# Q and K scores in a Performer layer: 128-row stacked matmuls replaced by 64-row matmuls on two row groups

## The edit

The parts now lie in `k_part0` / `q_part0` (high) and `k_part1` / `q_part1` (low), each head in its own 64 partitions. One instruction of ScalarE and one of VectorE write a block's 128 partitions. A score is three matmuls of 64 rows, and the matmuls of the pair's two heads, in partitions 0 to 63 and 64 to 127, alternate.

```diff
-        kS = [at(f"k_stacked{j}", [P, NH // 2, N], f32r, region) for j, region in enumerate("qk")]
-        qS = [at(f"q_stacked{j}", [P, NH // 2, N], f32r, "slots", 8 * KB + 32 * KB * j) for j in range(2)]
+        kS = [at(f"k_part{j}", [P, NH // 2, N], f32r, region) for j, region in enumerate("qk")]
+        qS = [at(f"q_part{j}", [P, NH // 2, N], f32r, "slots", 8 * KB + 32 * KB * j) for j in range(2)]
...
                     for n in range(2):
-                        for j in range(2):
-                            for i in range(2):
+                        for part_, i in ((0, 0), (0, 1), (1, 0)):
+                            for j in range(2):
+                                head = slice(DH * j, DH * (j + 1))
                                 last = nc.tensor.matmul(banks[j][:, M * n:M * (n + 1)],
-                                                        source[j][:, pair, nodes(2 * s + n)], proj_r[i][:],
-                                                        start=i == 0, stop=i == 1)
-                            if n == 1:
-                                last.then_inc(full, 1)
+                                                        source[part_][head, pair, nodes(2 * s + n)], proj_r[i][head, :],
+                                                        start=(part_, i) == (0, 0), stop=part_ == 1)
+                                if n == 1 and part_ == 1:
+                                    last.then_inc(full, 1)
...
-                    for j in range(2):
-                        head = slice(DH * j, DH * (j + 1))
-                        last = nc.scalar.activation(dest[j][head, m, half(h)], psA[head, i % BANKS, :],
-                                                    ACT.Identity, bias=bias[head, :])
-                    last.then_inc(hi_ready, 1)
+                    nc.scalar.activation(dest[0][:, m, half(h)], psA[:, i % BANKS, :], ACT.Identity,
+                                         bias=bias).then_inc(hi_ready, 1)
...
-                    for j in range(2):
-                        head, other = (slice(DH * x, DH * (x + 1)) for x in (j, 1 - j))
-                        last = nc.vector.scalar_tensor_tensor(out=dest[j][other, m, half(h)], in0=psA[head, i % BANKS, :],
-                                                              scalar=col_sb[head, column:column + 1],
-                                                              in1=dest[j][head, m, half(h)].bitcast(f32),
-                                                              op0=ALU.add, op1=ALU.subtract)
-                    last.then_inc(a_empty, 1)
+                    nc.vector.scalar_tensor_tensor(out=dest[1][:, m, half(h)], in0=psA[:, i % BANKS, :],
+                                                   scalar=col_sb[:, column:column + 1],
+                                                   in1=dest[0][:, m, half(h)].bitcast(f32), op0=ALU.add,
+                                                   op1=ALU.subtract).then_inc(a_empty, 1)
```

## The program it belongs to

```python
def _softmax_kernel(x, proj, is_query):
    dh = x.shape[-1]
    data_norm = dh ** (-0.25)
    ratio = proj.shape[0] ** (-0.5)
    dd = jnp.einsum('bhnd,md->bhnm', x * data_norm, proj)     # the scores
    diag = 0.5 * jnp.sum(x * x, axis=-1) * data_norm ** 2
    if is_query:
        stab = jnp.max(dd, axis=-1, keepdims=True)
    else:
        stab = jnp.max(dd, axis=(-1, -2), keepdims=True)
    return ratio * (jnp.exp(dd - diag[..., None] - stab) + EPS_K)
...
q = heads(h @ Wq[l] + bq[l]); k = heads(h @ Wk[l] + bk[l]); v = heads(h @ Wv[l] + bv[l])
qp = _softmax_kernel(q, proj[l], True)
kp = _softmax_kernel(k, proj[l], False)
attn = _linear_attention(qp, kp, v)
```

## Where the time went without the edit

| | |
|---|---|
| time, median of 3 runs | 1220.77 us (1220.13 to 1227.12) |
| span of the profiled execution | 1218.3 us |
| TensorE (PE) busy | 1112.5 us, 91% |
| its weight loads (PEld) busy | 901.0 us, 74% |
| VectorE (DVE) busy | 782.8 us, 64% |
| ScalarE (ACT) busy | 345.8 us, 28% |
| granted TensorE clock, mean | 0.965 |
| chain that ended last | PE 75%, DVE 17%, ACT 3%, issue 2%, POOL 2% |

### Its profile

The page is one execution under the profiler, slowest core; times in us unless marked ns, Lnnn a source line. Parts: engine busy times, 40 slices in busy tenths (PEclk is TensorE's granted clock), DMA queues, the critical chain, the costliest instruction groups (busy, mean ns, idle before and its releaser), DMA issues.

```text
span 1218.3 us, 15560 instructions
## 1 busy us (share of the span) xinstructions
PE 1112.5 (91%) x5696; PEld 901.0 (74%) x5696; DVE 782.8 (64%) x1639; ACT 345.8 (28%) x614; POOL 164.3 (13%) x130
## 2 busy tenths in 40 slices
PE   3989898999999996988889999999999998997895
PEld 3766898987777775766889977777778886886431
DVE  6587777679674657577777678765644147129656
ACT  4346334325221210237334225121210110001212
POOL 4230202000000003200202000000004125002116
PEclk8999989999999998999999999999999999999797
DMA  6210101003221022000101004111525111010001
GB/s 207 116 67 1 36 1 31 6 5 101 73 61 53 9 78 74 0 1 0 36 1 36 1 5 138 54 44 52 212 69 203 36 36 34 1 34 0 1 5 65
DMA packets 34796, 60.39 MB, mean 50 GB/s; under 512 B 19456, under 2 KB 20416, under 8 KB 34080
## 3 DMA queue, kind: packets, MB, share of 16 engines
q1 hardware_dynamic: 12352, 40.23, 10.2%
q10 hardware_dynamic: 22368, 19.11, 4.9%
HBM read 48.85 MB, written 10.49 MB: 49 GB/s over the span
## 4 chain that ended last, share of the span: by engine, by line
PE 75%; DVE 17%; ACT 3%; issue 2%; POOL 2%; DMA 0%; POOLq 0%; ACTq 0%; DVEq 0%
PE ps_a L491 9%; PE ps_a L493 8%; PE ps_a L492 8%; PE ps_v L491 8%; PE ps_v L493 8%; PE ps_v L492 8%; PE ps_v L667 5%; PE ps_a L750 5%; PE ps_v L680 3%; PE ps_v L853 3%; DVE qmax L1462 2%; PE ps_a L610 2%; PE ps_v L512 2%; DVE ht_lo L1263 2%; PE ps_a L512 2%
## 5 line engine op out<-in xcount | busy, mean ns | idle before, releaser
L491 PE MATMUL ps_a<-ht_hi,w_hi 128*128 128x512 f32 x496 | 196.4, 396 | 1.7 <-DVE headmask_r L1334 0.9
L493 PE MATMUL ps_a<-ht_hi,w_lo 128*128 128x512 f32 x496 | 193.7, 391 | 0.0
L492 PE MATMUL ps_a<-ht_lo,w_hi 128*128 128x512 f32 x496 | 193.6, 390 | 0.0
L878 ACT ACTIVATE work<-ps_a,col_sb 128x512 f32<-128x512 f32 x96 | 66.6, 718 | 216.7 <-PE ps_a L493 147.4
L491 PE MATMUL ps_v<-w_hi,ht_hi 128*128 128x512 f32 x224 | 91.0, 406 | 23.6 <-POOL w_lo L1102 10.3
L491 PEld LDWEIGHTS ps_a<-ht_hi,w_hi 128*128 128x128 f32 x496 | 93.6, 189 | 24.9 <-DVE headmask_r L1334 1.3
L1492 DVE TENSOR_TENSOR xm<-ps_v,xm 128x512 f32<-128x512 f32 x80 | 55.3, 691 | 87.7 <-PE ps_v L493 87.1
L493 PEld LDWEIGHTS ps_a<-ht_hi,w_lo 128*128 128x128 f32 x496 | 93.4, 188 | 20.0
L492 PEld LDWEIGHTS ps_a<-ht_lo,w_hi 128*128 128x128 f32 x496 | 93.6, 189 | 19.4
L1261 DVE CAST ht_hi<-work 128x512 fp32r<-128x512 f32 x64 | 41.0, 641 | 100.5 <-PE ps_a L493 97.0
L491 PE MATMUL ps_v<-w_hi,f_hi 128*128 128x512 f32 x256 | 101.6, 397 | 0.0
(11 more groups left out here) (206 smaller groups left out, 2145.1 us busy)
## 6 DMA issues: line engine op xcount, KB each, us to landing
stage<-wstream SPq DMA_DIRECT2D x62, 512.0 KB, 3.6
adj_d<-adj_win ACTq DMA_DIRECT2D x16, 256.0 KB, 2.8
adj<-adj_d ACTq DMA_DIRECT2D x2, 2048.0 KB, 12.6
xt_d<-xt_hi SPq DMA_DIRECT2D x2, 1024.0 KB, 5.0
xt_d<-xt_lo SPq DMA_DIRECT2D x1, 2048.0 KB, 11.4
ht_hi<-xt_d ACTq DMA_DIRECT2D x1, 2048.0 KB, 8.1
ht_lo<-xt_d ACTq DMA_DIRECT2D x1, 2048.0 KB, 12.8
x_again<-x ACTq DMA_DIRECT2D x8, 256.0 KB, 9.4
```

The lines of the kernel that those rows point to most:

```text
L491: nc.tensor.matmul(ps, left[0], right[0], start=first, stop=False)
L492: nc.tensor.matmul(ps, left[0], right[1], start=False, stop=False)
L493: return nc.tensor.matmul(ps, left[1], right[0], start=False, stop=last)
L878: nc.scalar.activation(work[:, n % 4, :], psA[:, i % BANKS, :], func, **how).then_inc(a_empty, 1)
```

## On the chip

New time over old: 0.9962, so close to no change.

The changed kernel takes 1215.82 us (median of 20 runs, 1211.76 to 1221.53) and the kernel before 1220.45 us (20 runs, 1215.42 to 1227.38). The ratio is 0.9962 with a 95% interval of 0.9947 to 0.9978: faster by 4.6 us, where 18 us were forecast (8 from the evictions, 10 from the scores). The profiled execution took 1213.61 us, its span is 1211.8 us.

A forecast was written before the change was run, and what follows sets the result against it. The prediction took the evictions to stand in the chain while Q and K are computed, and TensorE to limit attention: 1220.8 - 8 (evictions) - 10 (scores) = 1203 us, range 1188 to 1217.

The forecast's parts named there:

- Evictions, forecast 8 us: Writes of Q and K, 55 to 133 us: paired 64-partition instructions become one, 10.4 us for both layers, counted as 8.
- Overlap of the pairs: Attention's scores: matmuls on different row groups run together, so six pairs cost 0.77 us, 0.26 us less than eight matmuls.
- Scores, forecast 10 us less: Attention's scores: 0.26 us less in each of 64 steps, 16.5 us at most, of which 10 us were kept.
- the limit of attention: Attention: TensorE was taken to be the limit, so a shorter score shortens the stage.
- eight bursts that wait anyway: Attention: eight of the 64 score steps were said to wait on VectorE anyway.
- The busy shares of 94% and 92%: Attention's two stretches: TensorE busy for 103.8 of 110 us and 102.5 of 112 us, read as TensorE being the limit.
- The rival named in the prediction: Attention's scores: pairs do not overlap, 33 us more, 1246 us in all; chance 0.1 for slower by over 1%.

## Afterwards

### Why the prediction was right in direction and wrong in size

The forecast was 18 us less, 8 from the evictions (the writes of Q's and K's parts) and 10 from the scores; 4.6 us were measured. 1215.82 us still lies inside the range that was given, 1188 to 1217 us, but at its upper edge, where the range allows for almost no gain; that it lies there does not bear out the 10 us of the scores.

The main cause of the measured 4.6 us: the evictions brought about 10 us, and the new scores took more than half of that back. With the wide evictions and the old 128-row scores the kernel took 1211.03 us for 1221.43 us of before (10.4 us faster); with the new scores and the evictions still in halves it took 1229.08 us (7.7 us slower). The two add up to 2.7 us, the whole change to 4.6 us; the rest lies within their intervals. At full clock the new scores bring nothing, because the borders of a 64-row burst and the waits for VectorE take up what the pairs save; that they lose time is for the most part TensorE's clock, worth 7.9 us.

**Evictions, forecast 8 us: right.** One instruction over 128 partitions takes as long as one over 64 (0.680 us for 0.678 us on ScalarE, 0.746 us for 0.750 us on VectorE), so half the work went. In the traces of the whole change attention begins 3.3 us earlier in the first layer, and the second layer's stretch up to attention is 5.1 us shorter; with the wide evictions alone it is 2.6 and 5.0 us. The clock does not explain it: with the wide evictions alone TensorE spent 82 us at half clock, as before.

**Overlap of the pairs: right.** The step that carried the forecast, that two matmuls on different row groups run together, holds: both heads start at one time, a pair every 0.115 to 0.12 us. The Trainium skill's page "TensorEngine Tiling (Array Packing)", section "Tiling Modes", says that different tiles can load weights and multiply in parallel; the trace agrees, with those 0.12 us a pair.

**Scores, forecast 10 us less: the step that failed.** A burst is the group of score matmuls for one pair of heads in one step, eight before and twelve after. The forecast took TensorE for the limit of attention, so that every shorter burst shortens it; it took 0.26 us off each of 64 bursts and struck off 6.5 us for the borders and for eight bursts that wait anyway. Three things were wrong in it.

- The borders were too cheap. One way into the 64-row form and back costs 0.39 us: a 128-row matmul put into the middle of a burst lengthened its step by 0.51 us, a further 64-row pair at the same place by 0.12 us. Six overlapping pairs save about 0.33 us a burst (1.03 us less 6 x 0.117 us), so a step with Q's scores, transposes and outputs alone went from 3.60 to 3.66 us. The same page of the Trainium skill, in the same section, says that a change of the tiling mode drains the engine; the trace agrees in that the change costs time, 0.39 us for both ways, part of it paid by the matmuls before and behind the burst.
- More than half of the bursts end at VectorE, not eight. Each layer has six mixed steps, which hold one burst of Q and two of the next pair's K each, 36 of the 64 bursts. In four of the six, examined in both layers, TensorE waits for VectorE's evictions of K's scores: with a third of those K matmuls left, the stretch from Q's scores to the next transposes stayed at 5.07 us (5.08 us in the changed kernel). At full clock these steps take 8.25 and 7.68 us, as before (8.29 and 7.68 us). In the other two, the first of each layer, it waits for the same evictions too (1.22 and 2.84 us in the changed kernel's first layer). VectorE's pace even governs the step in front of a mixed one: 0.51 us of work put there came back as a shorter wait (both steps together 11.88 us, without it 11.91 us). The busy shares of 94% and 92% that the forecast leaned on did not show this, because they average over steps with different limits, and because slow matmuls at half clock count as busy.
- The time saved in a mixed step became a longer wait, and the clock fell behind it. TensorE waited 1.74 us where it had waited 1.39 us, and ran the outputs behind at 1.2 GHz more often: after 13 of 16 waits of 1.73 or 1.74 us (two profiles of the changed kernel and one of the new scores with the old evictions), after 2 of 14 of 1.39 or 1.40 us (the kernel before, and the wide evictions with the old scores). The time at half clock rose from 82 to 103 us. That this is the cause, and costs 8 us, was shown by giving TensorE useless work there: with the K scores done twice the wait shrank to 0.42 us, none of the eight mixed steps examined lost its clock, and the kernel took 1207.38 us, 7.9 us less than the changed kernel beside it. Four steps in a row, one with contexts, one with Q's scores alone and two mixed (6 to 9), tell it by themselves: 31.2 to 31.3 us before and 31.3 us with the K scores done twice, both at full clock, 32.3 to 34.0 us in the changed kernel. The Trainium skill's page "TensorE: Matmul & The Clock Gate", in Part 1, puts it that "the default state is throttled, and activity releases the throttle"; the trace agrees in that the kernel with more matmuls had the higher mean clock (0.969 for 0.957).

**The rival named in the prediction**, pairs that do not overlap and 1246 us, did not come about; the score part is slower for other reasons, and only by 7.7 us.

What is left open: the border was measured in the middle of a burst, not separately on its way in and out. Why steps 4 and 8 lost their clock in one execution and not in another at the same wait was not tried, and the length of the wait alone does not decide it: in the profile with matmuls put into the bursts 2 of 4 waits of 1.72 to 1.74 us were followed by a fall, and in the second step of each layer TensorE kept its clock behind waits of 2.84 and 2.70 us in the changed kernel and lost it behind 2.08 and 1.86 us in the kernel before.

### What to carry to other kernels

Before two short matmuls are packed side by side, weigh what the pairs save (here 0.33 us for six pairs) against the price of the two borders (0.39 us); a longer packed run has the same two borders, so packed bursts are better gathered together than spread among full-height ones (worked out from these prices, not tried). Before a matmul group is shortened, see step by step who ends the next wait: where another engine does, the saving becomes idle time, and idle time on TensorE can cost its clock. An instruction that evicts 128 partitions for the price of 64, in writes that stood in the chain, was worth 10.4 us here.

### What was not expected of the hardware

- Removing work from TensorE made the kernel slower, and adding work made it faster: with 192 matmuls less 1236.50 us at a mean granted clock of 0.930, with 288 more 1207.38 us at 0.969, around 1215.31 us at 0.957.
- The granted clock dropped to half behind 13 of 16 waits of 1.73 or 1.74 us and behind 2 of 14 of 1.39 or 1.40 us; behind eight waits of 0.42 to 0.46 us it did not. Where it dropped, the outputs that followed took up to 3.6 us for 1.9 us. But TensorE also kept its clock behind waits of 2.70 and 2.84 us.
- Going between 64-row and 128-row matmuls is not free: 0.39 us for one way out and back with f32r operands of 256 moving columns, more than three pairs of 64-row matmuls cost (0.117 us each).
